# Flamingo gated block on one core: attention outputs packed by DMA into two dense tiles before the output projection

### What is the reference?

```python
def _L0_xattn_ref(x, mem, Wq, Wkv, Wout, bout):      # b = 8, n = 512, dim = 256, h = 16, d = 16
    q = x @ Wq
    xc = jnp.concatenate((mem, x), axis=1)
    k, v = jnp.split(xc @ Wkv, 2, axis=-1)
    q, k, v = (to_heads(q), to_heads(k), to_heads(v))
    dots = jnp.einsum('bhid,bhjd->bhij', q, k) * scale
    dots = jnp.where(mask[None, None], -jnp.inf, dots)
    attn = jax.nn.softmax(dots, axis=-1)
    out = jnp.einsum('bhij,bhjd->bhid', attn, v)
    return out.transpose(0, 2, 1, 3).reshape(b, n, dim) @ Wout + bout
...
x = x + jnp.tanh(g_xattn[0]) * _L0_xattn_ref(_layernorm(x), ctx_1024, Wq, Wkv, Wout, bout)
x = x + jnp.tanh(g_ffn[0]) * _L0_ffn_ref(_layernorm(x), w_red, wg, w1, b1, w2, b2)   # top-1 of 8 experts
```

### What was edited?

Each quarter's output goes from PSUM into one of two buffers (`raw`). Eight DMAs per quarter, on the sync queue, move its value rows into one of two dense tiles (`pk`, 128 rows each, all of them values) and its four rows of sums to HBM. Once a batch, in the first quarter of the next one, the sync queue reads the 16 rows of 512 sums back as a tile of 128x64, VectorE inverts it in step 6, the queue writes the inverses to HBM, waits for that, and issues 16 DMAs that each spread one head's inverses over 16 rows. GpSimd adds the bias to the residual, and multiplies two tiles in place of four. The output projection sums over two tiles of 128 rows in place of four. In V all unused columns are ones. The adding of the sums on GpSimd, and the four reciprocals and four shuffles per batch on VectorE, are gone. The diff, cut to its core:

```diff
--- before.py
+++ after.py
@@ -18,7 +18,8 @@
 HEADS, DH = 16, 16
 QUADS = 4
 HQ = HEADS // QUADS
-SN = DH // QUADS
+CH = 8
+PK = 16 * 2 * HQ
 NB = T // P
 KB = KEYS // P
 KC = D // P
@@ -217,11 +218,7 @@
             @block.gpsimd
             def _(pool):
 
-                pool.memset(vs[:], 0.0).then_inc(ones_set, 1)
-                pool.wait_ge(ones_set, 1)
-                for q in range(QUADS):
-                    pool.memset(vs[:, q, :, :, DH + SN * q:DH + SN * (q + 1)], 1.0).then_inc(ones_set, 1)
-                    pool.wait_ge(ones_set, q + 2)
+                pool.memset(vs[:], 1.0).then_inc(ones_set, 1)
 
                 def rstd(b):
 
@@ -322,7 +319,7 @@
                             ins = act.activation(vs[:, :, 2 * t + n, :, 0:DH],
                                                  psV[t % 2][:, n, :].rearrange("p (q h d) -> p q h d", q=QUADS, h=HQ), ACT.Copy)
                         ins.then_inc(v_out, 1)
-                act.wait_ge(ones_set, 1 + QUADS)
+                act.wait_ge(ones_set, 1)
                 peel(2, lambda p: body(0, p))
                 with act.Fori(1, B // 2) as i:
                     for p in range(2):
@@ -391,7 +388,7 @@
     return eng.tensor_tensor(lo, t, hi, ALU.subtract)
 
 
-def attend(nc, c, ar, x, w1, b1, w2, parts_d, v_d, rows_d):
+def attend(nc, c, ar, x, w1, b1, w2, parts_d, v_d, sums_d, inv_d, rows_d):
 
 
 
@@ -412,9 +409,11 @@
         nm = [sb(f"nm{p}", [P, NB, HQ], F32) for p in range(2)]
         mp = sb("mp", [P, NB, 2, HQ], BF16)
         mT = [sb(f"mT{p}", [MROWS, T], BF16) for p in range(2)]
-        osb = sb("osb", [P, T], F32)
-        lsum = sb("lsum", [P, T], F32)
-        ot = [sb(f"ot{q}", [P, T], F32) for q in range(QUADS)]
+        raw = [sb(f"raw{p}", [P, T], F32) for p in range(2)]
+        pk = [sb(f"pk{k}", [P, T], F32) for k in range(KC)]
+        ot = [sb(f"ot{k}", [P, T], F32) for k in range(KC)]
+        lc = sb("lc", [P, T // CH], F32)
+        li = sb("li", [P, T // CH], F32)
         xres = sb("xres", [P, NB, D], F32)
         row = sb("row", [P, NB, ROW], F32)
         st = sb("st2", [P, NB, 6], F32)
...
@@ -466,8 +465,9 @@
         col_done, col_read = sem("col_done"), sem("col_read")
         pv_done = sem("pv_done")
         shift_made, shift_in = sem("shift_made"), sem("shift_in")
-        o_out, l_out, l_inv, r_out, ot_done = (sem(n) for n in ("o_out", "l_out", "l_inv", "r_out", "ot_done"))
-        raw = [osb] + ot[1:]
+        pk_in = [sem(f"pk_in{p}") for p in range(2)]
+        o_out, l_inv, r_in, ot_done, xb_done = (sem(n) for n in ("o_out", "l_inv", "r_in", "ot_done", "xb_done"))
+        l_in, l_st = sem("l_in"), sem("l_st")
         x_in = sem("xres_in")
         chain = sem("chain")
         ve_done, rstd_done = sem("ve_done"), sem("rstd2_done")
@@ -548,6 +548,25 @@
                     sp.dma_start(qs[q][SROWS:SROWS + MROWS, :, :],
                                  src[:].unsqueeze(1).to_broadcast([MROWS, HQ, T])).then_inc(shift_in, 16)
 
+                def repack(n, q):
+                    sp.wait_ge(o_out, n + 1)
+                    for h in range(HQ):
+                        o, r = 64 * (q % 2) + DH * h, raw[q % 2]
+                        sp.dma_start(pk[q // 2][o:o + DH, :], r[32 * h:32 * h + DH, :]).then_inc(pk_in[q % 2], 16)
+                        sp.dma_start(sums_d[HQ * q + h:HQ * q + h + 1, :], r[32 * h + DH:32 * h + DH + 1, :]).then_inc(pk_in[q % 2], 16)
+
+                def spread(tb):
+                    for p in range(2):
+                        sp.wait_ge(pk_in[p], 2 * PK * (tb + 1))
+                    sp.dma_start(lc[:], sums_d.rearrange("h (c n) -> (h c) n", c=CH)).then_inc(l_in, 16)
+                    sp.wait_ge(l_inv, tb + 1)
+                    sp.dma_start(inv_d.rearrange("h (c n) -> (h c) n", c=CH), li[:]).then_inc(l_st, 16)
+                    sp.wait_ge(l_st, 16 * (tb + 1))
+                    for k in range(KC):
+                        for h in range(P // DH):
+                            o = P // DH * k + h
+                            sp.dma_start(hT[DH * h:DH * (h + 1), k, :], inv_d[o:o + 1, :].to_broadcast([DH, T])).then_inc(r_in, 16)
+
                 sp.dma_start(b1n, b1.rearrange("e (c p) -> (e c) p", p=P)).then_inc(bias_in, 16)
                 send_shift(0, 1)
                 sp.wait_ge(pad_set, 2)
@@ -563,6 +582,10 @@
                             load_stack(sp, ar, parts_d, bn, qn)
                             wait(sp, pv_done, 4 * n)
                             load_v(sp, ar, v_d, bn, qn)
+                        if q == 1 and not first:
+                            sp.wait_ge(ot_done, KC * b)
+                        if not (first and q == 0):
+                            repack(n - 1, (q - 1) % QUADS)
                         if q == 3:
                             if not first:
                                 sp.wait_ge(col_done, cols_r.count(b, kind, "tail", 5))
@@ -572,6 +595,8 @@
                             sp.dma_start(stage[q][:].rearrange("p (k n) -> p k n", n=D),
                                          w2[bass.ds(b, 1), q * FF // 2:(q + 1) * FF // 2, :]
                                          .rearrange("a (k p) n -> p (a k) n", p=P)).then_inc(w2_in[q], 16)
+                        if q == 0 and not first:
+                            spread(b - 1)
                         if not (last and q == QUADS - 1):
                             send_shift((q + 1) % QUADS, cols_r.count(b, kind, "shift", q))
 
@@ -579,10 +604,13 @@
 
                 sp.wait_ge(pv_done, 4 * B * QUADS)
                 sp.wait_ge(row_out, 16 * NB * (B - 1))
+                repack(B * QUADS - 1, QUADS - 1)
                 for w in range(4):
                     if w >= 2:
                         sp.wait_ge(w1_lo[w - 2], 1)
                     load_w1(sp, c, w1, w, w1_in)
+                    if w == 0:
+                        spread(B - 1)
 
                 sp.wait_ge(pad_ready, 1)
                 for e in range(E):
@@ -600,18 +628,13 @@
                     pool.wait_ge(ve_done, tb + 1)
                     pool.tensor_tensor(rs[:], ve[:], c["mhalf"][:, 0:NB], ALU.pow).then_inc(rstd_done, 1)
 
-                def gather(b, q):
-
-                    pool.wait_ge(o_out, QUADS * b + q + 1)
-                    if q > 1:
-                        pool.wait_ge(l_out, (QUADS - 1) * b + q - 1)
-                    pool.tensor_tensor(lsum[:], osb[:] if q == 1 else lsum[:], raw[q][:], ALU.add).then_inc(l_out, 1)
-
                 def divide(tb):
 
-                    for q in range(QUADS):
-                        pool.wait_ge(r_out, QUADS * tb + q + 1)
-                        pool.tensor_tensor(ot[q][:], raw[q][:], hT[:, q % 2, :], ALU.mult).then_inc(ot_done, 1)
+                    pool.wait_ge(x_in, 16 * (tb + 1))
+                    pool.tensor_tensor(xres[:], xres[:], c["boutb"][:].unsqueeze(1).to_broadcast([P, NB, D]), ALU.add).then_inc(xb_done, 1)
+                    pool.wait_ge(r_in, 16 * (P // DH) * KC * (tb + 1))
+                    for k in range(KC):
+                        pool.tensor_tensor(ot[k][:], pk[k][:], hT[:, k, :], ALU.mult).then_inc(ot_done, 1)
 
                 def scatter(tb):
                     pool.wait_ge(idx_ready, tb + 1)
@@ -623,10 +646,7 @@
                 def body(b, first, last):
                     for q in range(QUADS):
                         n = b * QUADS + q
-                        if q >= 2:
-                            gather(b, q - 1)
                         if q == 0 and not first:
-                            gather(b - 1, QUADS - 1)
                             divide(b - 1)
                         if q in (1, 3):
                             k = q // 2
@@ -646,7 +666,6 @@
                                 pool.wait_ge(row_out, 16 * NB * b)
 
                 iterate(pool, body)
-                gather(B - 1, QUADS - 1)
                 divide(B - 1)
                 low_w1(pool, c, 1, w1_hi).then_inc(w1_lo[1], 1)
                 rstd(B - 1)
@@ -668,23 +687,10 @@
                     dve.wait_ge(shift_made, N_M * n + 1)
                     dve.tensor_tensor(mp[:, :, 1, :], nm[q % 2][:], mp[:, :, 0, :], ALU.subtract).then_inc(shift_made, 1)
 
-                def sums(tb, part):
-
-                    if part < 4:
-                        dve.wait_ge(l_out, (QUADS - 1) * (tb + 1))
-                        piece = lsum[:, part * P:(part + 1) * P]
-                        ins = dve.reciprocal(piece, piece)
-                        if part == 3:
-                            ins.then_inc(l_inv, 1)
-                    else:
-                        q = part - 4
-                        dve.wait_ge(l_inv, tb + 1)
-                        if q >= 2:
-                            dve.wait_ge(ot_done, QUADS * tb + q - 1)
-                        dve.sem_inc(passed_dve, 1)
-                        dve.stream_shuffle(hT[:, q % 2, :], lsum[:],
```

(61 more changed lines are left out.)

### What did one profiled run look like?

How to read it: one execution, slowest core, us unless ns; L and a number is a source line. 1 busy time by engine, 2 the same in 40 slices (tenths; PEclk the granted TensorE clock), 3 DMA queues, 4 the chain that set the end, 5 groups by cost and what they waited for, 6 DMA issues and landing times. The chain is left out here.

```text
span 1339.7 us, 29277 instructions
## 1 busy us (share of the span) xinstructions
PE 1188.6 (89%) x9266; PEld 675.7 (50%) x9267; DVE 865.2 (65%) x1493; ACT 717.2 (54%) x1585; POOL 291.2 (22%) x270
## 2 busy tenths in 40 slices
PE   4888857999999999999999999999999329999997
PEld 2555533344444444444444444444443218999997
DVE  6333313877867867867867867867861636666665
ACT  1555522366666666666656656666656414444442
POOL 4424312001202202202202202302302421111111
PEclk9999987799999999999999999999999659999999
DMA  3575795465644644644644654654401636666663
GB/s 126 216 278 222 258 189 214 72 99 91 105 85 85 106 81 79 104 87 83 103 84 79 104 87 75 102 92 76 93 2 34 250 121 230 231 229 232 228 233 117
DMA packets 85379, 180.33 MB, mean 135 GB/s; under 512 B 11534, under 2 KB 52177, under 8 KB 79058
## 3 DMA queue, kind: packets, MB, share of 16 engines
q1 hardware_dynamic: 81874, 171.24, 51.8%
q0 software_dynamic: 3456, 8.46, 1.8%
HBM read 91.36 MB, written 46.35 MB: 103 GB/s over the span
## 5 line engine op out<-in xcount | busy, mean ns | idle before, releaser
L661 DVE TENSOR_REDUCE nm<-psA 128x1 f32<-128x640 f32 (+3 forms) x512 | 510.8, 1017 | 156.4 <-PE psA L965 153.5
L921 ACT ACTIVATE wide<-psS 128x512 f32<-128x512 f32 (+1 forms) x896 | 451.3, 574 | 246.0 <-PE psS L985 126.3
L982 PE MATMUL psS<-W 104*128 104x512 bf16 (+3 forms) x1024 | 298.2, 346 | 24.9 <-ACT wide L921 23.8
L994 PE MATMUL psO<-wide,W 128*32 128x512 f32 (+3 forms) x2048 | 229.5, 532 | 0.0
L982 PEld LDWEIGHTS psS<-W 104*128 104x128 bf16 x1024 | 92.2, 98 | 241.6 <-ACT wide L921 182.0
L963 PE MATMUL psA<-W 96*128 96x512 bf16 x512 | 201.7, 394 | 12.3 <-PEq L177 7.5
L964 PE MATMUL psA<-W 96*128 96x128 bf16 (+3 forms) x512 | 157.2, 307 | 0.0
L1322 ACT ACTIVATE g<-fH,b1T 128x128 f32<-128x128 f32 x320 | 91.2, 368 | 117.9 <-PE fH L1411 114.5
L1411 PE MATMUL fH<-hh,wide 128*128 128x128 bf16 x1920 | 121.8, 221 | 5.1 <-DVE hh L1348 5.1
L1411 PEld LDWEIGHTS fH<-hh,wide 128*128 128x128 bf16 x1920 | 115.0, 99 | 7.3 <-issue 5.6
L965 PE MATMUL psA<-mask_q,identb 128*128 128x128 bf16 x512 | 115.2, 225 | 0.0
(11 more groups left out here) (167 smaller groups left out, 1370.6 us busy)
## 6 DMA issues: line engine op xcount, KB each, us to landing
wide<-W SPq DMA_DIRECT2D x40, 1024.0 KB
W<-qk_parts SPq DMA_DIRECT2D x192, 128.0 KB, 5.1
qk_parts<-part SPq DMA_DIRECT2D x16, 1152.0 KB, 4.4
v_quads<-vs SPq DMA_DIRECT2D x8, 2048.0 KB, 7.4
W<-v_quads SPq DMA_DIRECT2D x32, 512.0 KB, 7.0
W<-qk_parts SPq DMA_DIRECT2D x192, 64.0 KB, 4.6
stage<-in_L_ffn_w_dram SPq DMA_DIRECT2D x16, 512.0 KB, 7.6
wide<-in_L_ffn_w_dram SPq DMA_DIRECT2D x4, 2048.0 KB, 8.3
```

What stands on the lines that cost most here:

```text
L661: dve.tensor_reduce(nm[q % 2][:, i, h:h + 1], ps[:, 0:TM + (i + 1) * P], AX.X, ALU.max, negate=True).then_inc(row_read, 1)
L921: act.activation(pr[g % 2][:, h, 512 * k:512 * k + width(bank)], psS[cols_r.bank(kind, "exp", q, u, k)][:, 0:width(bank)], ACT.Exp).then_i ...
L982: ins = pe.matmul(ps[:, at:at + nq], ks[q][0:SROWS + MROWS, h, kb * P:(kb + 1) * P], qs[q][0:SROWS + MROWS, h, q0:T], start=True, stop=not ...
L994: ins = pe.matmul(psO[32 * h:32 * h + 32, q0:T], vq[q][:, kb, h, :], pr[g % 2][:, h, at:at + T - q0], start=kb == 0, stop=kb == KB - 1)
```

### How fast was the old version?

| | before |
|---|---|
| measured time, median of 3 | 1341.2 us |
| profiled execution, time | 1341.46 us |
| profiled execution, span | 1339.7 us |
| mean granted TensorE clock | 0.953 |
| PE busy | 1188.6 us (89%) |
| PE weight loads busy | 675.7 us (50%) |
| DVE busy | 865.2 us (65%) |
| ACT busy | 717.2 us (54%) |
| POOL busy | 291.2 us (22%) |
| between 540 and 1020 us | PE 459.9, DVE 357.0, ACT 301.7, POOL 93.4 us of 480 |
| between 1062 and 1100 us | PE 7.7, DVE 20.4, ACT 11.3, POOL 11.6 us of 38 |
| W2 load, 512 KB, issue to landing | 7.3 us (median in the attention stage) |

### What happened to the run time?

Slower: a run takes 3.1% more time than it did.

The changed kernel takes 1383.26 us (median of 4, 1380.01 to 1384.55) beside 1341.32 us for the kernel before: ratio 1.0309, 95% interval 1.0288 to 1.033. It is 42 us slower. The forecast was slower by 21 us.

What follows compares the result with a forecast made beforehand. The prediction took TensorE to set the time between the first and last batch. From 1341 us, +15 us for seven batches and +6 us at the end gave 1362 us, expected between 1328 and 1384 us.

Steps and rivals of the forecast that it cites:

- the two places: Loop: seven batches each lose 6.2 and gain 4.0 us, +15 us; end before the experts: +6 us.
- TensorE sets the time: Between first and last batch, VectorE's row maxima and ScalarE's exponentials wait for TensorE more than it waits for them.
- the dropped products are worth 4.0 us per batch: Output projection: eight fewer products per batch at 0.50 us each, 4.0 us per batch, 32 us in all.
- VectorE's reciprocals and shuffles: VectorE loses four reciprocals and four shuffles per batch, which TensorE hardly waits for.
- the sums arrive at 453 us: Sync queue, a batch's first quarter: the read of the sums, behind 512 KB of W2, is done at 453 us.
- TensorE stops for 4.5 us: VectorE waits in step 6; TensorE fills two more score banks, then stops from about 450 to 454.6 us.
- The single steps: Sync queue: packing copies issued by near 447 us, landed behind V near 450, sums read by 453.
- the shift rows leave late and cost 1.7 us more per batch: After store and 16 spreading copies, shift rows leave near 462.5, not 455.6 us: 1.7 us at next quarter's start.
- the end grows by 10 us, less 4 us of products: Before the experts: second W1 split near 1066, not 1053.1 us, delays the last norm; net +6 us.

### Why was the prediction wrong?

The direction and the two places were right, the size was not: 1362 us forecast, 1383.26 measured, so +21 us forecast and +42 measured. In the profiled executions the loop, from the start of the second batch to the last copy of attention's output out of PSUM, grew by 23.4 us (15 forecast) and the end, from attention to the experts, by 15.6 (6 forecast).

**The main cause.** The change put a chain of small, dependent DMAs (pack, read the sums, store the inverses, spread them) into the one queue that also feeds TensorE with its stacks (queries and keys of the next quarter) and shift rows (the maxima that it takes off the scores). In the first quarter of a batch (the one from 440.60 us) VectorE waits 4.9 us for the sums, TensorE 4.3 us for VectorE, and then TensorE runs 5.9 us at half its clock. That quarter grew from 21.5 to 28.6 us in the profile. With the read of the sums and their inversion left out for all batches but the last, and the 16 spreading DMAs issued as two, the kernel took 1326.0 us, 57 us less than the changed kernel and 16 us less than the one before, with all packing copies still in place; its batches took 96.8 us against 103.9. With the read and inversion left out alone it took 1372.3 us, since TensorE then waited for the shift rows that stood behind the spread, and with the two spreading DMAs alone 1380.9 us: two waits lay behind each other, and taking one away showed the other.

**Forecast: TensorE sets the time, and the dropped products are worth 4.0 us per batch.** Right, a little high. The second quarter fell from 29.0 to 25.2 us, 3.8 us, and with the products computed twice the time rose by 23.7 us, 3.4 us for each of seven batches. VectorE's reciprocals and shuffles were forecast to be worth nothing, and the first quarter without the waits took 21.4 us against 21.5 with them in the kernel before.

**Forecast: the sums arrive at 453 us, TensorE stops for 4.5 us.** Right. The times were counted in a quarter that began at 436.98 us, so the sums were put 16.0 us behind its start; they came 15.8 us behind it (456.35 in a quarter that began at 440.60), and TensorE stopped for 4.3 us there, 4.8 on the mean of six batches. The single steps were less exact, and their errors cancelled: the packing copies landed later than forecast, the read was issued 14.1 us behind the quarter's start and not 13, and it then took 1.6 us and not 3. Part of the delay is data ahead in the queue: with the loads of V and W2 put behind the spread the stop fell to 2.8 us, though the whole kernel took 1411.0 us, as the shift rows then stood behind those loads. In the Trainium skill, *DMA: Bandwidth & Descriptors*, section "Queues, rings and completion order", the transfers of one issuing engine are taken in ring order on each DMA engine. The runs here agree: the read of the sums lands in 1.7 us as the median, and in 6.9 us once, behind 2 MB of W1.

**The term that was missing: the clock.** The sum priced the stop by its length alone. In that batch the granted clock was 0.50 for 5.86 us behind the stop, which costs about half of that: 7.1 us more in that quarter are 4.3 of stop and 2.8 of slow clock. On the mean of six batches the same 7.1 us are 4.8 of stop and 2.3 of the slow clock behind it (the granted clock of each of these quarters is 0.88 on the mean), some 16 us for seven batches. This is the step that failed in the loop. The Trainium skill, *TensorE: Matmul & The Clock Gate*, section "What's actually happening", names 1.2 GHz as the level of an array that has been idle and 2.4 GHz as that of a busy one; the trace shows just these two here, 0.50 for the 5.86 us behind the stop and 1.00 after them.

**Forecast: the shift rows leave late and cost 1.7 us more per batch.** Wrong in the changed kernel as it is: they were ready at 466.25 us, when the spread's issues had ended (465.63), so the stop before had already delayed them, and TensorE did not wait for them. It is a limit that waits behind the first one, as the main cause says. By luck this term of 12 us for seven batches, which was not there, hid most of the missing clock; so the loop came only 8 us above its forecast.

**Forecast: the end grows by 10 us, less 4 us of products.** This step failed too, and by more: it grew by 15.6 us. The delay of the second part of W1 (the experts' first weights, loaded and split in parts) was seen but too small. Its split began 29.8 us after the start of the last copy out of PSUM (1091.56 - 1061.74; 13.2 us before the change), 16.6 us later and not 13; 4.8 us of this pass with the last copy and its packing issues, which stand ahead of even the first W1 load (issued at 1066.55 us; before the change at the start of the last copy). Taking off 4 us for products was the error of reasoning: the norm waited for GpSimd, which was busy with that split until 1103.2 us, 7 us after VectorE had the variances, so faster products gave nothing back there. The run with the products computed twice agrees: its end was 1.0 us longer. The sums themselves were read behind 2 MB of W1: VectorE inverted them 12.7 us after that last copy started, where before the change it began 2.0 us after. By the rows, 7.6 of the 15.6 us lie ahead of the variances (ready 34.5 us after the last copy's start, 26.9 before the change), 6.7 are GpSimd's split behind them, and 1.3 lie behind the norm.

**What stays open.** What the end would give back with either the W1 loads or the sums on time. With the spread in two issues it gave back 2.5 us, as VectorE was then held for 7.8 us; with GpSimd's norm ahead of its split it took 3.3 us more, as VectorE was held for 7.9 us. Both runs are blurred by this, and a run with the last batch's sums alone was not made. Open too is the part of the 42 us that the profiled execution, the fastest of the four, does not hold.

### What carries over to other kernels?

Before work is moved onto DMAs, write down the whole order of the queue that will carry them: each issue took 0.3 to 0.8 us here (0.43 for a row of 2 KB, 0.42 for 512 KB of W2), a dependent trip of 32 KB 1.4 to 2.1 us in the loop, and everything urgent behind them (here the shift rows) can pay too. Put a wait into an in-order engine only where the data has surely landed: VectorE's wait of 4.9 us for sums that the output projection needs only in the next quarter stopped TensorE. A later place for this wait was not run here. A stop of TensorE cost more than its length, here 7.1 us for 4.3. When one wait is taken away and the time hardly falls, look in the trace for the next one behind it before the theory is dropped.

### What did the runs show of the hardware that was not expected?

- GpSimd can hold an instruction of VectorE until its own has ended. A copy of 128x4 that takes 0.17 us took 7.91 us while GpSimd ran a 7.92 us subtraction of 128x4096, and a cast of 128x4 took 7.80 us in another run; before the change the same cast took 3.19 us (1061.61 us), until GpSimd's split ended. Not every instruction is held: beside the same splits an addition of 128x256 from PSUM took its usual 0.42 us, and four means and variances 0.38 us. The Trainium skill, *SBUF — State Buffer*, section "SBUF: two separate sides", calls the port pair that the two share "an exclusive lock, not a bandwidth split"; these rows agree with it.
- One DMA that spreads 8 rows over 128 partitions took 0.65 us to issue, where eight DMAs of one row each took 8 x 0.42 us for the same bytes. In this kernel the time fell by it only where TensorE waited for what stood behind: by 46 us with the read of the sums left out, by about 2 us with it in place.
- Equal batches of one execution differ by 1.5 us: in the changed kernel the third quarter took 27.6 us at a granted clock of 1.00 in one batch and 29.2 us at 0.94 in the next.
